# Audio tower on eight cores: one root chain of 40 columns in steps 2 to 4, and the first weights centred by a TensorE product

## The chip, the cores and the metric

One Trainium2 chip, eight cores, one launch. Each core computes its own slice of the positions (47 of 374 per batch row, one more as padding) of all eight batch rows; the cores don't talk to each other. The metric is the device time of the slowest core, in microseconds. Engines: TensorE (PE; PEld are its weight loads), VectorE (DVE), ScalarE (ACT), GpSimd (POOL), SyncE (SP, which here issues loads).

## The reference, cut to what matters

```python
h = x[:, None, :]                                   # 8 x 1 x 120000 samples
for w, g, b, s in zip(conv_ws, ln_gs, ln_bs, strides):
    h = conv1d(h, w, s)                             # layer 0: 10 taps, stride 5; then 3,3,3,3,2,2 taps, stride 2
    h = gelu(layernorm_over_channels(h) * g + b)    # 128 channels
out = layernorm(h) @ proj_w + proj_b                # 192
h = out + attention(layernorm(out))                 # 12 heads, normed values as queries and keys
h = h + experts(layernorm(h))                       # top 2 of 8 experts, and a shared one
```

The layer norm of layer 0 needs the variance over the 128 channels of each position. The kernel never forms those channels for it. With w0 centred over its channels, the sum of squares of a position is the quadratic form of its ten samples with the Gram matrix of the centred weights, x' (w0' w0) x. The samples are then scaled by one over the root, and layer 0's convolution gives normed channels at once. The other layers take their sums of squares from the convolution's result (bn_stats); their weights are centred too, so that the mean is zero.

## The kernel before, in words

**Tiling.** A core's samples are cut into six steps of 4096 layer-0 positions, each in eight chunks of 512 columns. A window tile holds 80 rows (2 halves x 10 taps x 4 chunks) by 512 columns; the same windows come from memory a second time, turned (128 positions x 4 blocks x 80). The layers behind follow in the same step or one later, in four groups: G0 and G1 are layer 1, G2 is layer 2, G3 is layers 3, 4 and 5 (from steps 2, 3 and 4 on). UNITS (line 59) is the written order of the sixteen units of 512 columns in a step; every engine works through it.

**Around one unit.** TensorE convolves into Y (line 606, in f16 high and low parts), VectorE takes statistics (L872), a chain of seven operations for one over the root (rsqrt_ops, L778, lines 782 to 790, the fourth and fifth with two instructions each), and scales (L888); TensorE turns the result (L628); ScalarE does the gelu with gain and bias (L1086) and the f16 high part (L408); POOL, at some places VectorE, subtracts for the low part (L444), which the next convolution waits for.

**The windows of a step g** (Gram part). gram_z on TensorE (L552): windows by Gram matrix, four blocks, into a PSUM bank. gram_q on VectorE (L821): times the turned windows. gram_rsqrt_ops (L823): the sum over taps (L828), 32 columns; the root chain on 32 columns, each operation behind a wait for the one before; then the scaled windows (L838). gram_turn on TensorE (L559) turns them back, gram_scale on VectorE (L855, L857) makes their high and low halves, and three transfers by SP stack these for layer 0 (layer0, L632; L650). In the opening layer 0's first four units take the halves directly (L643 to L646). The next step's layer 0 uses what this step's Gram part made; windows -1 and 0 are both made in the opening.

**Steps 2 to 4** are those in which group G3 is active and windows are still made. norm(G3, n, True) (L897) weaves the two chains: from the second operation of the group's chain on it puts one operation of the window's chain behind each operation of the group's, and behind each scale.

**The opening.** SP issues, in order: the front constants (mask and w0, L472), the turned windows of -1 (L452), the row-wise copies of w0 (L484), windows 0, layer 1's weights, turned windows 0, the other weights. ScalarE's queue issues windows -1 and then identity and gains ("lasting", L1067). VectorE centres w0 (L804 to L806); TensorE turns it (L536) once the identity is there; VectorE copies it out, spread to 80 columns (L808); TensorE multiplies it by itself (L539); VectorE masks the product (L813), which is the Gram matrix. Behind that VectorE takes the row means (L815, L816) for a chain on POOL and ScalarE that makes the stacked weights of layer 0 (L1166 to L1178). Then gram_q(-1), the means of layer 1's weights (L938, L939, behind a wait for their load), gram_rsqrt(-1), gram_q(0), gram_scale(-1), centring and splitting layer 1's weights, gram_rsqrt(0).

TensorE fills its waits there with products of a cleared tile, 512 columns each (start_busy, L530); the counts are written by hand:

```python
START_FILL = {"loads": 6, "expanded": 1, "masked": 2, "roots": 4, "scaled": 3}
...
            gram_z(-1)
            gram_z(EARLY_GRAM)
            start_busy("roots")
            gram_turn(-1)
            start_busy("scaled")
```

"loads" stands before the wait for the constants, "expanded" behind L536, "masked" behind L539, "roots" behind the second Gram product, "scaled" behind the first turn of scaled windows.

Of the kernel before, what the change touches and what calls it, by code (L numbers as in the profile page):

```python
# [12 lines left out]
ALU = mybir.AluOpType  # L13
# [25 lines left out]
FRONT_SIZES = {"mask": XROWS, "w0": CH, "w0_rows": QUAD * CH, "take_high": 1}  # L39
# [48 lines left out]
GRAM_OPS, GRAM_FROM = ROOT_OPS + 1, 1  # L88
# [9 lines left out]
START_FILL = {"loads": 6, "expanded": 1, "masked": 2, "roots": 4, "scaled": 3}  # L98
# [129 lines left out]
def conv_tower(nc, d, keep):  # L228
# [3 lines left out]
    with ctx:  # L232
# [11 lines left out]
        w0 = front[0:TAPS[0], FRONT["w0"]]  # L244
# [4 lines left out]
        w0sum = sb("w0_sum", [TAPS[0], 1])  # L249
        w0c = sb("w0_centred", [TAPS[0], CH])  # L250
# [29 lines left out]
        roots = {k: [sb(f"rsqrt_{k}_{n}", [128, w]) for n in range(3)] for k, w in (("g", 8), ("x", 32))}  # L280
# [19 lines left out]

        consts_in = sem("consts_in")
# [7 lines left out]
        w0_centred = sem("w0_centred")  # L309
# [159 lines left out]
        def _(sp):  # L469
            small = slice(0, FRONT["w0"].stop)  # L470
# [12 lines left out]
            load_turned_on(sp, -1)  # L483
# [42 lines left out]
        def _(pe):  # L526
# [37 lines left out]
            start_busy("roots")  # L564
            gram_turn(-1)
# [212 lines left out]
        def rsqrt_ops(tiles, source, n, at=0):  # L778
# [3 lines left out]
            yield lambda: v.tensor_scalar(x, source, 0.0, EPS_SUM, ALU.max, ALU.add)  # L782
# [7 lines left out]
            yield lambda: v.scalar_tensor_tensor(y1, a, NEWTON2[1], y0, ALU.add, ALU.mult)  # L790

        @block.vector
        def _(dve):
            done = [0]

            def chained(ins):
# [10 lines left out]
            dve.wait_ge(w0_turned, 1)  # L807
            nc.vector.tensor_copy(  # L808
                w0x[:].rearrange("p (j k q) -> p j k q", j=HALF, q=QUAD),
                GB[:, 0:TAPS[0]].unsqueeze(1).unsqueeze(3).to_broadcast([128, HALF, TAPS[0], QUAD]),  # L810
            ).then_inc(w0_expanded, 1)
# [11 lines left out]
            def gram_rsqrt_ops(g):  # L823
                dve.wait_ge(q_ready, g + 2)
                base = GRAM_OPS * (g + 1)
                bank = gram_bank(g)
                sums = bank[:, SUMS_AT:SUMS_AT + 32]
                yield nc.vector.reduce_sum(sums.rearrange("p (a q) -> p a q", q=QUAD),  # L828
                                           bank[:, 0:WIN_BLOCKS * XROWS].rearrange("p (a k q) -> p a q k", k=TAPS[0], q=QUAD),
                                           AX.X).then_inc(gram_link, 1)  # L830
                for n, op in enumerate(rsqrt_ops(gram_root[g], sums, 32)):
                    dve.wait_ge(gram_link, base + n + 1)
                    yield op().then_inc(gram_link, 1)
                dve.wait_ge(gram_link, base + GRAM_OPS)
# [7 lines left out]
            def gram_rsqrt(g):  # L842
                for _ in gram_rsqrt_ops(g):
                    pass
# [52 lines left out]
            def norm(g, s, and_gram=False, begun=False):  # L897
# [6 lines left out]
                for n, op in enumerate(rsqrt_ops(group_root[g], every_square, 8)):  # L904
                    norm_links[g][0] += 1
                    op().then_inc(link[g], 1)
                    if n >= GRAM_FROM:
                        next(gram, None)
                    dve.wait_ge(link[g], norm_links[g][0])
                for b in range(2):  # L910
                    scale(g, s, b)
                    next(gram, None)
                for _ in gram:
                    pass
# [1222 lines left out]
```

## Time and profile before

| | us |
|---|---|
| runs shown | 257.63 median of three (257.0 to 259.05) |
| the profiled execution, its own time | 258.09 |
| its span, slowest of eight cores (core 1) | 256.3 |
| spans of the eight cores | 254.0 to 256.3 |
| busy on core 1: PE, DVE, ACT, POOL | 233.0, 204.2, 164.2, 141.4 |

All rows below are of the profiled execution; times are microseconds from the first instruction of the core that is named. "xN" at the end of a timeline row says how many like instructions stand in it, and its second number is from the start of the first to the end of the last. The bracket gives the idle time of the engine just before, and what ended it. Ends of matmuls are modelled, so their starts are the better measure. A stage row gives its bounds and length, the busy time of each engine with the number of instructions, and then TensorE's granted clock as a share of full speed (0.50 is the low of its two levels), the share of the DMA engines and GB/s; a stage of step 2 reaches from that step's Gram product to the next one's.

### The profile page before, as it was taken

To read this page: it belongs to the slowest core of one execution; us is meant where nothing else is said; L and a number is where in the kernel's file an instruction comes from. 1 tells how busy PE (TensorE), PEld (TensorE's weight loads), DVE (VectorE), ACT (ScalarE), POOL (GpSimd) and SP (SyncE) were. 2 spreads that over 40 slices of the span, in tenths; PEclk is the share of its full clock that TensorE was granted. 3 is DMA by queue.
4 is the path that set the end of the run, shared out by engine and by line. 5 is a ranking of instruction groups with operands and counts; after the bars stand their busy time and mean duration, and the time that the engine had idled before them with its cause. 6 is when DMAs were issued, how large, how long until landed. Compare 5 with 4: busy or idle time off the path is not lost. (4 is left out here: it accounts for less than half of the span.)

```text
span 256.3 us, 7045 instructions; the slowest of 8 cores (254.0 to 256.3 us)
## 1 busy us (share of the span) xinstructions
PE 233.0 (91%) x2645; PEld 182.1 (71%) x2645; DVE 204.2 (80%) x701; ACT 164.2 (64%) x309; POOL 141.4 (55%) x166
## 2 busy tenths in 40 slices
PE   5989998998899999999998998799898997889994
PEld 1636967987799899889977997464444674746673
DVE  1688689989897888889875998977568968867975
ACT  2117697499478949877895763558165697645440
POOL 3605679569848958786986754393970050003341
PEclk9999999999999999999999999999999999579999
DMA  6601150033024003001700000000000000000001
GB/s 143 192 19 60 38 164 1 28 95 97 18 67 136 0 22 118 0 9 35 207 9 4 4 3 0 0 4 0 0 3 0 0 4 3 3 0 3 0 3 47
DMA packets 8395, 9.84 MB, mean 38 GB/s; under 512 B 1981, under 2 KB 7048, under 8 KB 8360
## 3 DMA queue, kind: packets, MB, share of 16 engines
q1 hardware_dynamic: 8120, 9.15, 13.0%
q8 instruction: 21, 0.34, 0.6%
q10 hardware_dynamic: 240, 0.24, 0.3%
q14 instruction: 14, 0.11, 0.2%
HBM read 7.73 MB, written 0.29 MB: 31 GB/s over the span
## 5 line engine op out<-in xcount | busy, mean ns | idle before, releaser
L444 POOL TENSOR_TENSOR act<-gelu,act 128x512 f16<-128x512 f32 (+2 forms) x91 | 94.8, 1050 | 45.5 <-ACT act L408 34.6
L606 PE MATMUL Y<-conv_w_high,act 128*128 128x128 f16 x1104 | 105.2, 221 | 4.1 <-POOL act L444 3.4
L606 PE MATMUL Y<-conv_w_low,act 128*128 128x128 f16 x552 | 97.1, 220 | 0.0
L606 PEld LDWEIGHTS Y<-conv_w_high,act 128*128 128x128 f16 x1104 | 88.4, 99 | 7.8 <-POOL act L444 5.9
L1086 ACT ACTIVATE gelu<-E,ident_and_gains,gain_scaled 128x512 f32<-128x512 f32 (+2 forms) x91 | 68.4, 758 | 40.0 <-PE E L650 21.5
L606 PEld LDWEIGHTS Y<-conv_w_low,act 128*128 128x128 f16 x552 | 54.6, 99 | 3.6 <-issue 0.3
L408 ACT ACTIVATE act<-gelu 128x512 f16<-128x512 f32 (+2 forms) x81 | 48.8, 610 | 0.8 <-POOL act L436 0.6
L872 DVE BATCH_NORM_STATS2 stats<-Y 128x6 f32<-128x256 f32 x96 | 36.5, 421 | 8.2 <-PE Y L606 7.7
L628 PE MATMUL E<-ident_and_gains,scaled 128*128 128x128 f32 x186 | 28.8, 276 | 3.2 <-DVE scaled L888 2.9
L888 DVE TENSOR_TENSOR scaled<-Y,rsqrt_g 128x512 f32<-128x512 f32 (+3 forms) x49 | 30.6, 659 | 0.8
L2005 POOL TENSOR_TENSOR hidden_low<-hidden,hidden_high 128x384 f16<-128x384 f32 x9 | 8.4, 930 | 34.5 <-ACT hidden_high L1724 34.5
L628 PEld LDWEIGHTS E<-ident_and_gains,scaled 128*128 128x128 f32 x186 | 20.4, 141 | 7.0 <-DVE scaled L888 4.8
L650 PE MATMUL E<-windows_stacked,w_stacked 120*128 120x512 f16 x44 | 17.3, 394 | 2.1 <-ACT gelu L1086 1.9
L656 PE MATMUL Y<-conv_w_high 128*128 128x512 f16 (+1 forms) x64 | 14.7, 369 | 0.0
L1086 ACT ACTIVATE E<-E,ident_and_gains,gain_scaled 128x512 f32<-128x512 f32 (+2 forms) x9 | 5.1, 595 | 11.8 <-PE E L628 11.8
L1724 ACT ACTIVATE hidden_high<-hidden 128x384 f16<-128x384 f32 x9 | 4.7, 522 | 9.6 <-DVE hidden L1920 9.6
L1384 PE MATMUL bank<-conv_w_high 128*128 128x512 f16 x40 | 10.4, 402 | 0.0
L656 PEld LDWEIGHTS Y<-conv_w_high 128*128 128x128 f16 x64 | 6.1, 99 | 5.7 <-issue 0.5
L406 DVE CAST act<-gelu 128x512 f16<-128x512 f32 x10 | 5.2, 521 | 4.7 <-POOL act L436 4.6
L530 PE MATMUL Y<-idle_work 128*128 128x512 f16 x16 | 7.8, 630 | 1.2 <-DVE idle_work L802 1.2
L1995 POOL TENSOR_TENSOR values_and_one<-values_as_they_come,attn_scale 128x576 f32<-128x576 f32 x1 | 1.1, 1147 | 13.4 <-DVE values_normed_halves L1843 13.4
L1929 DVE SCALAR_TENSOR_TENSOR resid<-bank,cw,resid 128x192 f32<-128x192 f32 x24 | 8.3, 411 | 0.1
(421 smaller groups left out, 437.0 us busy)
## 6 DMA issues: line engine op xcount, KB each, us to landing
windows_stacked<-windows_high_low SPq DMA_DIRECT2D x33, 40.0 KB
raw<-in_w SPq DMA_DIRECT2D x6, 192.0 KB, 2.9
raw<-in_w SPq DMA_DIRECT2D x12, 96.0 KB, 2.6
windows_turned<-in_windows_turned SPq DMA_DIRECT2D x6, 160.0 KB, 2.6
raw<-in_w SPq DMA_DIRECT2D x3, 288.0 KB, 4.2
windows<-in_windows SPq DMA_DIRECT2D x5, 160.0 KB, 2.6
conv_w<-in_wconv SPq DMA_DIRECT2D x1, 640.0 KB, 7.9
conv_w<-in_wconv SPq DMA_DIRECT2D x2, 192.0 KB, 6.4
```

The lines of the kernel that those rows point to most:

```text
L408: ins = nc.scalar.activation(dst, src, ACT.Copy)
L444: ins = ops.tensor_tensor(act_cols(layer, 1, col, cols, s), gelu_place(u, n)[:, c:c + cols], act_cols(layer, 0, col, cols, s), ALU.subtract)
L606: last = nc.tensor.matmul(Y[YPAIR[g]][:, n, :], src[:, part, c:c + 255:2], wt_part[:, w + tap, :], start=(k == 0), stop=(k == 3 * taps - 1))
L628: last = nc.tensor.transpose(E[bank_of(u, n)][:, t * 128:t * 128 + 128], T[YPAIR[g]][:, place, :], ident[:])
L650: nc.tensor.matmul(E[bank_of(u, n)][:], W0P[:, c % 4, :], S[:, c // 4, :], start=True, stop=True)\
L656: nc.tensor.matmul(dst, WH[:, 0, :], WH[:, 0:tiles, :].rearrange("p t c -> p (t c)"), start=True, stop=True)
L872: made = nc.vector.bn_stats(stats[:, p, :], pair)
L888: nc.vector.tensor_tensor(T[YPAIR[g]][:, p, :], Y[YPAIR[g]][:, p, :], group_root[g][5][:, p].unsqueeze(2).to_broadcast([128, len(places), ...
L1086: ins = nc.scalar.activation(gelu_place(u, n)[:, c:c + cols], E[bank_of(u, n)][:, c:c + cols], ACT.Gelu, scale=gain_s[:, layer:layer + 1], ...
L1384: nc.tensor.matmul(B[7][:], WH[:, 0, :], WH[:, 0:COLS // CH, :].rearrange("p t c -> p (t c)"), start=True, stop=True)
L1929: ins = v.scalar_tensor_tensor(h0[:, g, :], pair(out_banks(n), g), cw[:, g, e:e + 1], h0[:, g, :], ALU.mult, ALU.add)
L2005: nc.gpsimd.tensor_tensor(UL[:, n, :], U[n % 2][:], UH[:, n, :], ALU.subtract).then_inc(S["hid_low"], 1)
```

## The change

Two parts. In steps 2 to 4 the two woven chains become one: the sum over taps moves in front of the second half's statistics, one chain runs over 40 columns (8 of the group, 32 of the windows), whose first operation reads its two parts from two places and whose last writes them to two; then come the group's two scales, and the scaled windows behind them. In the opening the host lays out w0 already spread to 80 columns and a matrix of identity minus 1/128; their product on TensorE is the centred, spread w0, which VectorE copies out. The turned windows of -1 move from SP's queue to ScalarE's, in front of the identity and gains, and TensorE waits for the identity only at the first turn of scaled windows. The means of layer 1's weights move behind gram_rsqrt(-1) and gram_q(0). The counts of idle products change.

```diff
-FRONT_SIZES = {"mask": XROWS, "w0": CH, "w0_rows": QUAD * CH, "take_high": 1}
+FRONT_SIZES = {"mask": XROWS, "w0x": XROWS, "centre": CH, "w0_rows": QUAD * CH, "take_high": 1}
-START_FILL = {"loads": 6, "expanded": 1, "masked": 2, "roots": 4, "scaled": 3}
+START_FILL = {"loads": 4, "expanded": 1, "masked": 1, "roots": 6, "scaled": 2}
...
+        joint_root = root_tiles("gx", spare, 7 * CH, 40)
...
-            small = slice(0, FRONT["w0"].stop)
+            small = slice(0, FRONT["centre"].stop)
-            load_turned_on(sp, -1)
...
-            pe.wait_ge(lasting_in, 16)
-            pe.wait_ge(w0_centred, 1)
-            nc.tensor.transpose(GB[:, 0:TAPS[0]], w0c[:], ident[0:TAPS[0], 0:TAPS[0]]).then_inc(w0_turned, 1)
+            pe.wait_ge(consts_in, 16)
+            nc.tensor.matmul(GB[:, 0:XROWS], centre_channels, w0x_raw, start=True, stop=True).then_inc(w0_turned, 1)
...
             start_busy("roots")
+            pe.wait_ge(lasting_in, 16)
             gram_turn(-1)
...
-            yield lambda: v.tensor_scalar(x, source, 0.0, EPS_SUM, ALU.max, ALU.add)
+            yield lambda: [v.tensor_scalar(x[:, c:c + w], source, 0.0, EPS_SUM, ALU.max, ALU.add) for c, w, source in sources][-1]
...
-            yield lambda: v.scalar_tensor_tensor(y1, a, NEWTON2[1], y0, ALU.add, ALU.mult)
+            yield lambda: [v.scalar_tensor_tensor(dst, a[:, c:c + w], NEWTON2[1], y0[:, c:c + w], ALU.add, ALU.mult)
+                           for c, w, dst in results or [(0, n, y1)]][-1]
...
+            dve.wait_ge(w0_turned, 1)
+            nc.vector.tensor_copy(w0x[:], GB[:, 0:XROWS]).then_inc(w0_expanded, 1)
             dve.wait_ge(consts_in, 16)
-            chained(nc.vector.reduce_sum(w0sum[:], w0, AX.X))
-            chained(nc.vector.tensor_scalar(w0sum[:], w0sum[:], -1.0 / CH, None, ALU.mult))
-            nc.vector.tensor_tensor(w0c[:], w0, w0sum[:].to_broadcast([TAPS[0], CH]), ALU.add).then_inc(w0_centred, 1)
...
+            def norm_with_windows(s):
+                first_statistics(G3, s)
+                sums = gram_sums(s)
+                if half_tiles(G3, s, 1):
+                    dve.wait_ge(y_ready[G3], half_count(G3, s, 1))
+                    statistics(G3, s, half_tiles(G3, s, 1), link[G3], norm_links[G3])
+                dve.wait_ge(gram_link, gram_links[0])
+                for op in rsqrt_ops(joint_root, [(0, 8, every_square), (8, 32, sums)], 40,
+                                    results=[(8, 32, gram_root[s][5]), (0, 8, group_root[G3][5])]):
+                    norm_links[G3][0] += 1
+                    op().then_inc(link[G3], 1)
+                    dve.wait_ge(link[G3], norm_links[G3][0])
+                for b in range(2):
+                    scale(G3, s, b)
+                scale_windows(s)
...
             gram_q(-1)
+            gram_rsqrt(-1)
+            gram_q(EARLY_GRAM)
             dve.wait_ge(w1_in, 16)
             chained(centre_mean(first))
-            gram_rsqrt(-1)
-            gram_q(EARLY_GRAM)
             gram_scale(-1)
...
-                if active(G3, n):
-                    norm(G3, n, n <= GRAM_LAST)
+                if active(G3, n) and n <= GRAM_LAST:
+                    norm_with_windows(n)
+                elif active(G3, n):
+                    norm(G3, n)
...
             load_windows_on(act, -1)
+            load_turned_on(act, -1)
             act.dma_start(lasting[:], d["lasting"]).then_inc(lasting_in, 16)
...
-    front[:TAPS[0], FRONT["w0"]] = w0t
+    front[:, FRONT["w0x"]] = w0t.T[:, rows % 40 // 4]
+    front[:, FRONT["centre"]] = np.eye(CH) - 1.0 / CH
```

## Rows read from the trace of the kernel before

**Rows 1.** The cores: span and mean granted clock.
```profile
core 0: 255.4 us, clock 0.960
core 1: 256.3 us, clock 0.980
```

**Rows 2.** Stage of core 1: length, then busy PE, PEld, DVE, ACT, POOL.
```profile
59.13:81.95 22.82, 21.53 (x309) 19.75 (x310) 20.31 (x75) 17.45 (x29) 17.89 (x21) 1.00 0.27 79
```

**Rows 3.** Timeline, PE: the Gram product of step 1, core 0, then core 1.
```profile
35.26 1.02 PE L552 MATMUL gram_bank<-gram,windows 80*128 80x80 f32 x8
...
36.27 1.09 PE L552 MATMUL gram_bank<-gram,windows 80*128 80x80 f32 x8
```

**Rows 4.** Timeline, DVE, core 1, opening: start, length, line, tiles.
```profile
4.21 0.27 DVE L804 TENSOR_REDUCE w_sum<-front_constants 10x1 f32<-10x128 f32 x1 [3.07 <-DMA front_constants<-in_front]
...
6.76 0.24 DVE L813 TENSOR_TENSOR gram<-gram_bank,front_constants 80x80 f32<-80x80 f32 x1 [0.64 <-PE gram_bank L539]
...
9.24 0.50 DVE L821 TENSOR_TENSOR gram_bank<-gram_bank,windows_turned 128x320 f32<-128x320 f32 x1 [1.45 <-PE gram_bank L552]
...
11.02 0.50 DVE L828 TENSOR_REDUCE gram_bank<-gram_bank 128x32 f32<-128x320 f32 x1
11.55 0.20 DVE L782 TENSOR_SCALAR gram_bank<-gram_bank 128x32 f32<-128x32 f32 x1
...
13.37 0.49 DVE L838 TENSOR_TENSOR windows_scaled<-windows_turned,gram_bank 128x320 f32<-128x320 f32 x1
...
15.03 0.69 DVE L855 CAST windows_high_low<-gram_bank 80x512 f16<-80x512 f32 x1 [0.76 <-PE gram_bank L559]
```

**Rows 5.** Timeline, PE, core 1, opening.
```profile
5.56 0.27 PE L536 MATMUL gram_bank<-ident_and_gains,w_centred 10*128 10x10 f32 x1 [1.62 <-DMA ident_and_gains<-in_lasting]
...
6.17 0.55 PE L539 MATMUL gram_bank<-w_expanded 128*80 128x80 f32 x2
...
7.37 1.83 PE L552 MATMUL gram_bank<-gram,windows 80*128 80x80 f32 x8
...
10.70 1.91 PE L530 MATMUL Y<-idle_work 128*128 128x512 f16 x4
13.91 1.08 PE L559 MATMUL gram_bank<-ident_and_gains,windows_scaled 128*80 128x128 f32 x4 [1.30 <-DVE windows_scaled L838]
...
24.91 0.31 PE L606 MATMUL Y<-conv_w_low,act 128*128 128x128 f16 x1
```

**Rows 6.** Core 0, opening: high half, second turn, one stage.
```profile
15.99 0.69 DVE L855 CAST windows_high_low<-gram_bank 80x512 f16<-80x512 f32 x1 [0.76 <-PE gram_bank L559]
...
21.65 0.63 PE L559 MATMUL Y<-ident_and_gains,windows_scaled 128*80 128x128 f32 x4 [0.77 <-DVE windows_scaled L838]
...
7.60:17.80 10.20, 6.63 (x21) 3.69 (x22) 7.29 (x20) 1.25 (x3) 4.37 (x4) 0.50 0.36 108
```

**Rows 7.** DMA issues: KB each, us from issue to landing.
```profile
front_constants<-in_front SPq DMA_DIRECT2D x1, 256.5 KB, 5.1
windows<-in_windows ACTq DMA_DIRECT2D x1, 160.0 KB, 3.6
```

**Rows 8.** Timeline, DVE, core 1, step 3: group chain, scale, scaled windows.
```profile
84.67 0.17 DVE L782 TENSOR_SCALAR Y<-stats 128x8 f32<-128x8 f32 x1
...
86.76 0.68 DVE L888 TENSOR_TENSOR scaled<-Y,rsqrt_g 128x512 f32<-128x512 f32 x1
...
88.01 0.49 DVE L838 TENSOR_TENSOR windows_scaled<-windows_turned,gram_bank 128x320 f32<-128x320 f32 x1
```

**Rows 9.** Timeline, PE, core 1: waits behind the group's scale, steps 2 and 3.
```profile
67.30 0.23 PE L606 MATMUL Y<-conv_w_high,act 128*128 128x128 f16 x1 [0.76 <-POOL act L444]
...
87.50 0.66 PE L628 MATMUL E<-ident_and_gains,scaled 128*128 128x128 f32 x4 [0.31 <-DVE scaled L888]
...
89.43 0.38 PE L628 MATMUL E<-ident_and_gains,scaled 128*128 128x128 f32 x2
90.04 0.23 PE L606 MATMUL Y<-conv_w_high,act 128*128 128x128 f16 x1 [0.23 <-POOL act L444]
```

More of the change, by code:

```diff
@@ L87 @@
 ROOT_OPS = 7
-GRAM_OPS, GRAM_FROM = ROOT_OPS + 1, 1
 GRAM_LAST = STEPS - 2
@@ L243, in conv_tower @@
         mask = front[0:XROWS, FRONT["mask"]]
-        w0 = front[0:TAPS[0], FRONT["w0"]]
+        w0x_raw, centre_channels = front[:, FRONT["w0x"]], front[:, FRONT["centre"]]
         w0_rows = front[0:SROWS, FRONT["w0_rows"]].rearrange("p (q c) -> p q c", q=QUAD)
@@ L279, in conv_tower @@
         stats = sb("stats", [128, 4, BN])
-        roots = {k: [sb(f"rsqrt_{k}_{n}", [128, w]) for n in range(3)] for k, w in (("g", 8), ("x", 32))}
+        roots = {k: [sb(f"rsqrt_{k}_{n}", [128, w]) for n in range(3)] for k, w in (("g", 8), ("x", 32), ("gx", 40))}
         Y = [ps(f"Y{k}", [128, 8, CH]) for k in range(2)]
@@ L308, in conv_tower @@
         gains_ready = sem("gains_ready")
-        w0_centred = sem("w0_centred")
         w0_turned = sem("w0_turned")
@@ L821, in gram_q, with gram_sums, scale_windows @@
                 nc.vector.tensor_tensor(z, z, XT[(g + 1) % 2][:], ALU.mult).then_inc(q_ready, 1)
-            def gram_rsqrt_ops(g):
-                dve.wait_ge(q_ready, g + 2)
-                base = GRAM_OPS * (g + 1)
+            gram_links = [0]
+            def gram_sums(g):
                 bank = gram_bank(g)
                 sums = bank[:, SUMS_AT:SUMS_AT + 32]
[L828 to L834, printed above, removed]
+                dve.wait_ge(q_ready, g + 2)
+                gram_links[0] += 1
+                nc.vector.reduce_sum(sums.rearrange("p (a q) -> p a q", q=QUAD),
+                                     bank[:, 0:WIN_BLOCKS * XROWS].rearrange("p (a k q) -> p a q k", k=TAPS[0], q=QUAD),
+                                     AX.X).then_inc(gram_link, 1)
+                return sums
+            def scale_windows(g):
                 if g >= 0:
@@ L842, in gram_rsqrt @@
             def gram_rsqrt(g):
-                for _ in gram_rsqrt_ops(g):
-                    pass
+                sums = gram_sums(g)
+                for op in rsqrt_ops(gram_root[g], [(0, 32, sums)], 32):
+                    dve.wait_ge(gram_link, gram_links[0])
+                    gram_links[0] += 1
+                    op().then_inc(gram_link, 1)
+                dve.wait_ge(gram_link, gram_links[0])
+                scale_windows(g)
             def gram_scale(g):
@@ L895, in first_statistics, with norm @@
                 statistics(g, s, half_tiles(g, s, 0), link[g], norm_links[g])
-            def norm(g, s, and_gram=False, begun=False):
+            def norm(g, s, begun=False):
                 if not begun and half_tiles(g, s, 0):
@@ L902, in norm @@
                     statistics(g, s, half_tiles(g, s, 1), link[g], norm_links[g])
-                gram = gram_rsqrt_ops(s) if and_gram else iter(())
-                for n, op in enumerate(rsqrt_ops(group_root[g], every_square, 8)):
+                for op in rsqrt_ops(group_root[g], [(0, 8, every_square)], 8):
                     norm_links[g][0] += 1
                     op().then_inc(link[g], 1)
-                    if n >= GRAM_FROM:
-                        next(gram, None)
                     dve.wait_ge(link[g], norm_links[g][0])
@@ L911, in norm @@
                     scale(g, s, b)
-                    next(gram, None)
-                for _ in gram:
-                    pass
+            def norm_with_windows(s):
[4 more added lines that the diff above has]
+                    statistics(G3, s, half_tiles(G3, s, 1), link[G3], norm_links[G3])
+                dve.wait_ge(gram_link, gram_links[0])
+                for op in rsqrt_ops(joint_root, [(0, 8, every_square), (8, 32, sums)], 40,
[6 more added lines that the diff above has]
+                scale_windows(s)
             def norm_half_ops(g, s, b, links, made):
@@ L919, in norm_half_ops @@
                 statistics(g, s, half_tiles(g, s, b), links, made)
-                for op in rsqrt_ops(group_root[g], every_square[:, 4 * b:4 * b + 4], 4, 4 * b):
+                for op in rsqrt_ops(group_root[g], [(0, 4, every_square[:, 4 * b:4 * b + 4])], 4, 4 * b):
                     made[0] += 1
```

9 lines of the change are left out of this document (1 added, 8 removed).

## The prediction

> **What bounds the kernel now.** I read the cores' spans first, then one core cut into stages, then the opening on VectorE and on TensorE, last the stretch around the joint chain. The slowest core needs 256.3 us [rows 1]; the execution took 258.09, so 1.8 us lie around the span. It is 0.46 above the median of the runs, 257.63, and I work in its own time. The stage row shows what rules the middle: in step 2 TensorE is busy 21.53 of 22.82 us, VectorE 20.31 [rows 2]. A VectorE edit counts there only where TensorE waits for VectorE. The opening is another matter. The Gram product of step 1 starts at 35.26 on core 0 and 36.27 on core 1 [rows 3]; taken from the spans [rows 1], 220.1 and 220.0 remain. What the opening gains or loses on the slowest core reaches the end nearly whole.
>
> In the opening the chain is serial and no engine is full. On core 1 the constants land and VectorE starts centring w0 at 4.21; TensorE turns it at 5.56, having waited for the identity; L813 masks the Gram matrix at 6.76; the first Gram product begins at 7.37; VectorE multiplies it at 9.24 (0.50) but sums only at 11.02, because the means of layer 1's weights (L938, L939) stand between; scaled windows at 13.37; their f16 high half at 15.03 [rows 4, 5]. TensorE is at the low level: four idle products of 512 columns take 1.91 us, the last 0.63 long, so 0.427 apart, which is 1.2 GHz, and the convolution's products at 24.91 still last 0.31, not the 0.23 of later ones [rows 5, 9]. (Core 1's granted clock reads 1.00 before its first record, so I go by durations.) Core 0 is granted 0.50 from 7.6 to 17.8; its second turn, at 21.65, takes 0.63 where core 1's first takes 1.08, so it is high by then [rows 5, 6]. From its high half (15.99) to its step-1 product are 19.27 us; on core 1 36.27 - 15.03 = 21.24. The 1.97 between them is the price of the low clock through layer 0 and into the first convolution.
>
> **The opening, step by step, on core 1.**
> *Constants.* The first load grows from 208 to 288 columns of 128 rows, 104 to 144 KB. Behind it the turned windows (160 KB) leave SP's queue for ACT's, in front of the identity and gains; what stands after them on SP is issued one issue earlier, the identity one later. That is now needed first by the turn of scaled windows, past 12 us, so it holds nothing. All loads share one stream: from the first windows (0.74 + 3.6 = 4.34) to the row weights (1.64 + 5.1 = 6.74) [rows 7] 160 + 72 + 256.5 KB arrive in 2.4 us, 204 KB per us. 40 KB more cost 0.2; small and windows share, so up to 0.3, and I take 0.3: constants at 4.5. The row weights, in the same stream, come 0 to 0.3 later.
> *Product.* Removed: the three centring operations and the wait for the identity. Added: an f32 product of 128x128 by 128x80. The trace has none. Below it lies L536, about 0.3 to VectorE's copy, above it L539, 0.59 from start to L813. I take 0.6, the nearer in size; then the copy, 0.3, and L539, 0.59: L813 at 6.0 (6.76 before). The idle products behind L539 go from two to one, 0.43 less; the two held the Gram product at 7.37 where the mask was ready at 7.0. So it starts at 6.35, 1.0 earlier, and L821 at 8.25 (1.87 behind it, as now).
> *Weights behind the chain.* L828 follows L821 by 0.53: 8.8 (11.02 before). L838 2.35 later: 11.1, done 11.6.
> *TensorE.* The first window's Gram products last 1.83 with the tail of the last, 0.2, so the second's can follow after 1.6, and what stands behind those after 1.6 more: 6.35 to 9.6. Then six idle products instead of four, 6 x 0.427 = 2.56, until 12.2. So TensorE, not VectorE, is late next: the turn starts at 12.2, 0.6 after its input, the high half 1.12 later (13.91 to 15.03), at 13.3 instead of 15.03. The moved means (1.25 with their wait) fit in between. In return TensorE has no hole from 6.4 to layer 0, where now it idles 1.30 before the turn.
> *Clock.* Core 0 rose after a stretch that began with turn and idle products and ran on; the new block of idle products, turn and idle products is longer. I take it that every core is high before or soon after layer 0 starts, and so 19.3 from high half to step 1: 32.6 on core 1. A core whose windows and row weights land later, as on core 0, where the high half is 0.96 later, gets 13.3 + 0.5 and 33.1, for only the landing of the windows stays in its chain. The slowest core is then at 33.1, not 36.27: **-3.2 us**.
>
> **The joint chain, steps 2 to 4.** Now two chains are woven. One of 32 columns alone takes 1.82 (11.55 to 13.37) [rows 4]; the group's, woven, 2.09 (84.67 to 86.76), and the windows are scaled 3.34 after its start [rows 8]. The joint chain: an operation of 8 columns takes 0.17, of 32 0.20 [rows 4, 8], so 40 take 0.01 more, seven links 0.07: 1.89. First and last operation are split in two; an unlinked neighbour I price at 0.1, half of its duration: 2.09 in all. In front of it now stands the sum (0.50), 0.42 of it beyond what the second half's statistics cover: scale at 87.18 instead of 86.76, **+0.42**; windows at 88.2, +0.2. In step 2 there is no second half to cover, so +0.5. TensorE's turn that waits for this scale (87.50) comes as much later. But the next wait covers it: the two turns from 89.43 issue 0.11 apart, so TensorE is ready at 89.65 and waits for POOL until 90.04, 0.39 [rows 9]. So step 3 costs 0.03. Step 4 has three such turns, 0.28 of cover: +0.14. Step 2 has at least 0.76: 0. Behind it on VectorE stand the next statistics and the high/low pair, which wait for TensorE anyway. I take **+0.15** for all three; the ends are -0.1 (a link of 40 no dearer than a woven one) and +1.3 (0.5 + 0.42 + 0.42, no cover).
>
> The rows show what weaving bought: alone, the sum, the 32-column chain and the group's (1.82 less 0.03 on each of seven links, 1.6) would take 3.9; woven they took 3.34 with two scales among them. The Trainium skill, VectorE: DVE Perf Modes, section The DRAIN you can't avoid, says that a semaphore between instructions costs nothing extra, since the pipe drains either way. By it weaving buys nothing, and 19 instructions that become 12 free about 7 x 0.18 = 1.3 us of VectorE a step; it is a rival below.
>
> Sum: 258.09 - 3.2 + 0.15 = 255.04, rounded **255.0**, 2.6 under the median.
>
> **The rivals.**
> *Clock late.* On one core or more the rise falls behind the start of the first convolution, as on core 1 now. For: it differs by core [rows 5, 6]. Against: the longer unbroken block. Price up to the 1.97 above: 255.9 to 257.0; I say 256.4.
> *Joint chain not covered.* The cover is thin, and POOL or ScalarE may come later with it: 255.0 + 1.1 = 256.1.
> *Opening swallowed.* A later landing, or the row weights' chain on POOL, holds layer 0: about 257.6, no change. Against: spans move with starts [rows 1, 3].
> *VectorE gains.* If links turn out free and VectorE's work shorter, the group's scale comes earlier, and TensorE's wait of 0.31 before the turn [rows 9] goes in steps 3 and 4, with the 0.15: 254.3. Against: the 3.34 above.
> *Slower: the clock falls again.* With layer 0 done early and fast TensorE idles before the second turn; it waits 0.77 there on core 0 already [rows 6]. If the grant drops in that hole and stays low as for the 10.2 us of [rows 6], convolutions run at half speed. A microsecond at the low level costs 0.28 (1.97 over the at least 7.1 by which core 1 was low longer, 24.91 against 17.8) to 0.48 (all of it products): at 0.38 the 3.2 are gone after 8.4 us, and 10.2 give 255.0 + 3.9 = 258.9. Against: core 0 stayed high through just such a hole. The Trainium skill, TensorE: Matmul & The Clock Gate, section HAM oscillation — how this bites in real kernels, says that waits between bursts of products throttle the engine again; by that rule it would be this rival.
>
> **How the numbers follow.** A measurement of this kernel can tell about 1% (2.6 us) from no change, so faster means under 255.05. Chances: forecast 0.55, own range 254.0 to 255.9 (landings 0 to 0.6 later, joint -0.1 to +0.5), 0.33 of it under the bound; VectorE gains 0.07; late clock 0.17; joint uncovered 0.10; swallowed 0.05; clock falls 0.06. Faster: 0.33 + 0.07 = 0.40. Slower: the last, 0.06. The rest, 0.54, within 1%. The range reaches from 253.8, below the VectorE case, to 257.0, the end of the late clock; left out are the last rival, the swallowed one and a little below.
>
> **What would show it.** Right: L813 near 6.0, high halves at 13.3 to 13.8, step-1 products near 33 on all cores, 220 us from there to the end; the group's scale some 2.5 behind its statistics in steps 2 to 4, and Gram products of steps 1 to 4 still 22.8 apart. Wrong: first convolutions with products of 0.31 for more than 3 us on any core (clock); steps over 23.1 (joint chain); constants after 4.8; a step-1 product that doesn't follow its high half by about 19.3.

## The result and the profile after

The changed kernel takes 255.40 us in the median of 6 runs (254.9 to 255.77); the kernel before, in 6 runs beside it, 257.94. The ratio is 0.9896, 95% interval 0.9871 to 0.9920: 1% faster, with the whole interval under 1. The profiled execution took 254.9 us.

The cores' spans after the change (core, span, mean granted clock); all eight lie between 252.5 and 253.1, where two of them stood 0.9 apart in [rows 1]:

```profile
core 0: 252.8 us, clock 0.980
core 1: 253.1 us, clock 0.986
```

VectorE in the opening of core 1 (timeline: start, length, line, tiles), to be laid beside [rows 4]:

```profile
5.89 0.24 DVE L802 COPY w_expanded<-gram_bank 128x80 f32<-128x80 f32 x1 [4.75 <-PE gram_bank L532]
6.85 0.24 DVE L805 TENSOR_TENSOR gram<-gram_bank,front_constants 80x80 f32<-80x80 f32 x1 [0.72 <-PE gram_bank L535]
...
9.18 0.50 DVE L813 TENSOR_TENSOR gram_bank<-gram_bank,windows_turned 128x320 f32<-128x320 f32 x1 [1.03 <-PE gram_bank L548]
9.71 0.50 DVE L822 TENSOR_REDUCE gram_bank<-gram_bank 128x32 f32<-128x320 f32 x1
...
12.06 0.49 DVE L831 TENSOR_TENSOR windows_scaled<-windows_turned,gram_bank 128x320 f32<-128x320 f32 x1
...
14.22 0.69 DVE L853 CAST windows_high_low<-gram_bank 80x512 f16<-80x512 f32 x1 [0.53 <-PE gram_bank L555]
```

The masked Gram matrix (L805, 6.85) is no earlier than before (6.76). What is earlier comes behind it: the sums follow the multiplication by 0.53 instead of 1.78, and the windows are scaled 1.31 earlier. TensorE on the same core, beside [rows 5]:

```profile
5.13 0.72 PE L532 MATMUL gram_bank<-front_constants 128*128 128x80 f32 x2 [2.05 <-DMA front_constants<-in_front]
...
7.14 2.00 PE L548 MATMUL gram_bank<-gram,windows 80*128 80x80 f32 x8
...
10.64 2.77 PE L527 MATMUL Y<-idle_work 128*128 128x512 f16 x6
13.20 0.91 PE L555 MATMUL gram_bank<-ident_and_gains,windows_scaled 128*80 128x128 f32 x4
...
19.88 0.64 PE L555 MATMUL Y<-ident_and_gains,windows_scaled 128*80 128x128 f32 x4 [0.79 <-DVE windows_scaled L831]
20.35 0.22 PE L603 MATMUL Y<-conv_w_high,act 128*128 128x128 f16 x1
...
33.08 0.46 PE L548 MATMUL gram_bank<-gram,windows 80*128 80x80 f32 x3
```

The turn at 13.20 waits for nothing that VectorE does: the six idle products end there, so the hole of 1.30 is gone. The first convolution's products last 0.22, not 0.31, and the Gram product of step 1 is at 33.08 instead of 36.27 [rows 3]. Core 0, the stage that stood at 0.50 in [rows 6], and TensorE's products in it:

```profile
7.60:17.80 10.20, 9.76 (x37) 5.13 (x36) 7.95 (x25) 3.37 (x7) 4.26 (x5) 1.00 0.34 96
```

```profile
9.98 2.77 PE L527 MATMUL Y<-idle_work 128*128 128x512 f16 x6
...
14.54 0.38 PE L640 MATMUL E<-windows_high_low,w_first_high 80*128 80x512 f16 x1
14.75 0.38 PE L641 MATMUL E<-windows_high_low,w_first_low 80*128 80x512 f16 x1
```

TensorE is busy for 9.76 of these 10.20 us, where it was for 6.63 before. The 1.00 is not to be read as a high clock from 7.6 on, for time ahead of a core's first clock record counts as full: the six idle products start 0.43 apart (12.54 - 9.98 over six), as at 1.2 GHz, and only layer 0's products start 0.21 apart. On every core the record of the granted clock begins with its rise to the high level, at 13.4 to 14.4. From the high half to the step-1 product all eight cores need 18.86 to 18.89 us; before it was 19.27 to 21.29.

In the middle, step 2 of core 1 is as long as in [rows 2], 22.82, with 0.50 less VectorE:

```profile
56.09:78.91 22.82, 21.54 (x310) 19.80 (x311) 19.81 (x68) 17.44 (x29) 17.90 (x21) 1.00 0.25 72
```

Step 3 of core 1, the joint chain on VectorE, then TensorE behind it, beside [rows 8, 9]; the step's Gram product is at 78.91 here and at 81.95 before:

```profile
81.15 0.50 DVE L822 TENSOR_REDUCE gram_bank<-gram_bank 128x32 f32<-128x320 f32 x1
...
82.02 0.17 DVE L779 TENSOR_SCALAR Y<-stats 128x8 f32<-128x8 f32 x1
82.10 0.19 DVE L779 TENSOR_SCALAR Y<-gram_bank 128x32 f32<-128x32 f32 x1
82.32 0.20 DVE L780 TENSOR_SCALAR rsqrt_gx<-Y 128x40 int32<-128x40 int32 x1
82.56 0.21 DVE L781 TENSOR_TENSOR Y<-Y,rsqrt_gx 128x40 f32<-128x40 f32 x1
82.80 0.21 DVE L782 SCALAR_TENSOR_TENSOR Y<-Y,rsqrt_gx 128x40 f32<-128x40 f32 x1
82.92 0.19 DVE L783 TENSOR_TENSOR rsqrt_gx<-Y,rsqrt_gx 128x40 f32<-128x40 f32 x1
...
84.03 1.02 DVE L886 TENSOR_TENSOR scaled<-Y,rsqrt_g 128x512 f32<-128x512 f32 x2
84.96 0.48 DVE L831 TENSOR_TENSOR windows_scaled<-windows_turned,gram_bank 128x320 f32<-128x320 f32 x1
```

```profile
84.77 0.66 PE L625 MATMUL E<-ident_and_gains,scaled 128*128 128x128 f32 x4 [0.63 <-DVE scaled L886]
...
86.71 0.38 PE L625 MATMUL E<-ident_and_gains,scaled 128*128 128x128 f32 x2
87.00 0.23 PE L603 MATMUL Y<-conv_w_high,act 128*128 128x128 f16 x1
```

Counted from the Gram product, the scale comes at 5.12 instead of 4.81, TensorE's turn at 5.86 instead of 5.55 with a wait of 0.63 instead of 0.31. The convolution starts at 8.09 in both: the wait for POOL ahead of it (0.23 by the bracket in [rows 9], 0.39 by the starts of the turns) covers the whole delay, and the bracket after shows none.

### The profile page after: what moved, and what is told of

Its sections match the earlier page's. It is cut to its first block and busy times, and to the rows that moved or that the text cites. A ratio compares the mean times of both kernels' runs of the same rounds, so it can differ in the third digit from the quotient of the medians.

```text
span 253.1 us, 7020 instructions; the slowest of 8 cores (252.5 to 253.1 us)
## 1 busy us (share of the span) xinstructions
PE 227.3 (90%) x2644; PEld 179.3 (71%) x2644; DVE 202.3 (80%) x677; ACT 163.8 (65%) x309; POOL 141.4 (56%) x166
## 5 line engine op out<-in xcount | busy, mean ns | idle before, releaser
L603 PE MATMUL Y<-conv_w_high,act 128*128 128x128 f16 x1104 | 103.9, 219 | 3.4 <-POOL act L442 2.9
L603 PE MATMUL Y<-conv_w_low,act 128*128 128x128 f16 x552 | 96.0, 219 | 0.0
L1396 PE MATMUL bank<-conv_w_high 128*128 128x512 f16 x40 | 9.6, 379 | 0.0
L2007 POOL TENSOR_TENSOR values_and_one<-values_as_they_come,attn_scale 128x576 f32<-128x576 f32 x1 | 1.1, 1147 | 13.4 <-DVE values_normed_halves L1855 13.4
L1865 DVE TENSOR_TENSOR weights_turned_low<-bank,weights_turned_high 128x336 f16<-128x336 f32 x12 | 5.9, 505 | 2.6 <-ACT bank L1701 2.5
```

The costliest lines, as they stand in the source:

```text
L603: last = nc.tensor.matmul(Y[YPAIR[g]][:, n, :], src[:, part, c:c + 255:2], wt_part[:, w + tap, :], start=(k == 0), stop=(k == 3 * taps - 1))
L1396: nc.tensor.matmul(B[7][:], WH[:, 0, :], WH[:, 0:COLS // CH, :].rearrange("p t c -> p (t c)"), start=True, stop=True)
L1865: v.tensor_tensor(unit_weights(1, n), unit_scores(n), unit_weights(0, n), ALU.subtract).then_inc(S["p_low"], 1)
```

## The experiments

In each group the kernels shared a chip and the runs of the kernel before. Times of before in the three groups: 258.23 (17 runs), 258.54 (17), 258.14 (13).

**1. The two halves alone.** The kernel before with the joint chain only:

```diff
-                if active(G3, n):
-                    norm(G3, n, n <= GRAM_LAST)
+                if active(G3, n) and n <= GRAM_LAST:
+                    norm_with_windows(n)
...
```

> The joint chain of 40 columns in steps 2 to 4, the opening as in the kernel before. Theory A (the opening carries all, the joint chain is covered): no change, 257.9 within 0.5, ratio 0.998 to 1.002; the group's scale starts 0.3 to 0.5 us later behind its statistics in steps 2 to 4, and the Gram products of steps 2 to 4 stay 22.82 and 22.75 apart. Theory B (not covered): 0.4 us a step, 259.0, steps over 23.1. Theory C (links cost nothing, VectorE gains): 0.3 us less a step, 257.3.

Measured: 258.45 us, ratio 1.0008 (0.9988 to 1.0027); on core 1 the group's scale comes 5.12 behind step 3's Gram product, as in the changed kernel, and the Gram products stay 22.82 and 22.75 apart. And the changed kernel with the two woven chains of before, that is with the opening alone:

```diff
-                if active(G3, n) and n <= GRAM_LAST:
-                    norm_with_windows(n)
-                elif active(G3, n):
-                    norm(G3, n)
+                if active(G3, n):
+                    norm(G3, n, n <= GRAM_LAST)
...
```

> The opening of the changed kernel whole, the woven chains of before in steps 2 to 4. Theory A: as the changed kernel, 255.4, ratio about 0.990, step-1 Gram products at 32.3 to 33.1 on all cores and 220 us from there to the end. Theory B (the joint chain costs and hides part of the gain): 254.3. Theory C (the joint chain brings part of the gain): 256.0 or more.

Measured: 255.28, ratio 0.9891 (0.9868 to 0.9915). The opening is the whole gain; the joint chain shows neither cost nor gain (its interval reaches from 0.3 us less to 0.7 more). The profile of the opening alone showed something else. On cores 0 and 1 the clock rose at 12.4 and 12.6 and fell again at 19.2 and 19.4; core 0, by windows (PEclk is the third number from the end), and TensorE there:

```profile
12.40:19.20 6.80, 4.54 (x21) 1.57 (x20) 6.35 (x19) 3.75 (x6) 2.47 (x3) 1.00 0.23 69
19.20:22.60 3.40, 3.40 (x27) 3.02 (x28) 3.29 (x6) 1.70 (x4) 1.78 (x2) 0.51 0.04 12
```

```profile
19.10 0.98 PE L554 MATMUL Y<-ident_and_gains,windows_scaled 128*80 128x128 f32 x4 [0.86 <-DVE windows_scaled L828]
19.88 0.31 PE L602 MATMUL Y<-conv_w_high,act 128*128 128x128 f16 x1
```

Behind a wait of 0.86 most of the second turn and the first convolution run at 1.2 GHz (0.98 and 0.31, where core 1 of the changed kernel shows 0.64 and 0.22); core 1 of this run falls likewise behind a wait of 0.79. From high half to step 1 these two cores need 20.1, the six others, with waits of 0.78 to 0.87 in the same place, 18.87: 1.23 for 3.4 us, 0.36 for each, and they set the span.

**2. The order of the means.** The changed kernel with the means of layer 1's weights ahead of the first root chain again:

```diff
             gram_q(-1)
+            dve.wait_ge(w1_in, 16)
+            chained(centre_mean(first))
             gram_rsqrt(-1)
             gram_q(EARLY_GRAM)
-            dve.wait_ge(w1_in, 16)
-            chained(centre_mean(first))
```

> The changed kernel with the means of layer 1's weights ahead of the first root chain again, as before; product, loads, idle products and joint chain as in the changed kernel. Theory A (the order of the means carries the gain: it opens and closes the hole of TensorE ahead of the turn): the masked Gram matrix stays near 6.1, but the windows' sums come 0.7 to 1.3 later, high halves at 14.3 to 15.3, TensorE has a hole of 0.7 to 1.5 ahead of the turn, and on at least one core the clock rises after 16; step-1 products at 33.5 to 35.5; time 256.3 to 257.6. Rival B (the earlier Gram matrix by the product carries it): high halves near 13.5, time 255.2 to 255.8. Rival C (with the longer block of idle products the hole is filled, and only the landing of layer 1's weights counts): high halves later by the landing, but the clock up by 15 on every core, time 255.8 to 256.5.

Measured: 258.39 us, ratio 0.9999 (0.9985 to 1.0013): this one move undoes the whole gain, more than theory A gave it. VectorE and TensorE of its slowest core, 5:

```profile
9.06 0.50 DVE L813 TENSOR_TENSOR gram_bank<-gram_bank,windows_turned 128x320 f32<-128x320 f32 x1 [0.47 <-PE gram_bank L548]
11.19 0.55 DVE L947 TENSOR_REDUCE conv_w_sum<-conv_w 128x3 f32<-128x384 f32 x1 [1.62 <-DMA conv_w<-in_wconv]
...
11.98 0.50 DVE L822 TENSOR_REDUCE gram_bank<-gram_bank 128x32 f32<-128x320 f32 x1
```

```profile
10.52 2.77 PE L527 MATMUL Y<-idle_work 128*128 128x512 f16 x6
14.96 1.05 PE L555 MATMUL gram_bank<-ident_and_gains,windows_scaled 128*80 128x128 f32 x4 [1.67 <-DVE windows_scaled L831]
...
23.23 0.31 PE L603 MATMUL Y<-conv_w_high,act 128*128 128x128 f16 x1
```

VectorE stands 1.62 for the landing of layer 1's weights with the sums queued behind; TensorE then has a hole of 1.67, and the convolution at 23.23 still runs at the low level. Over the cores, high halves are at 14.25 to 17.00, and from there to step 1 it takes 18.9 to 21.1.

The counterpart keeps the order and takes the other part of the opening back: w0 centred on VectorE, turned by TensorE, the loads as before, the counts of idle products and the joint chain as in the changed kernel.

```diff
...
-            nc.tensor.matmul(GB[:, 0:XROWS], centre_channels, w0x_raw, start=True, stop=True).then_inc(w0_turned, 1)
+            nc.tensor.transpose(GB[:, 0:TAPS[0]], w0c[:], ident[0:TAPS[0], 0:TAPS[0]]).then_inc(w0_turned, 1)
...
```

> The changed kernel with w0 centred on VectorE and turned as before, and the loads in the old order and size; the order of VectorE's opening, the counts of idle products and the joint chain stay as changed. Theory A' (the changed trace: Gram matrix masked only 0.1 us earlier on the mean of the cores, since the larger first load took back what the product saved): the product and its loads are worth 0.1 to 0.4 us, 255.5 to 255.8. Theory P (as predicted): they are worth 0.7 to 1.0, 256.1 to 256.4, high halves near 14.3.

Measured: 255.98, ratio 0.9910 (0.9884 to 0.9935), between the two forecasts. The first Gram product is at 6.96 in the mean of the cores, 6.42 in the changed kernel. By the medians product and loads are worth 0.6 to 0.7 us where the order is right (255.40, and 255.28 for the opening alone, which shared this run's group), but the intervals overlap, so this is not shown. By the run above they are worth next to nothing where the order isn't right: there the sums wait for the landing of the weights. In the profiled execution the clock of core 6 fell again, as in run 1 (20.11 from high half to step 1). What was not run is the new order alone on the kernel before, with its own counts.

**3. Chain or clock.** The kernel of the means ahead, with the hole filled:

```diff
-START_FILL = {"loads": 4, "expanded": 1, "masked": 1, "roots": 6, "scaled": 2}
+START_FILL = {"loads": 4, "expanded": 1, "masked": 1, "roots": 10, "scaled": 2}
```

> The kernel of the means ahead with 10 idle products instead of 6 in the hole ahead of the turn. Theory A (of what the old order costs, one part is the chain, which waits for the landing of layer 1's weights, and one part the clock, which falls or rises late for the hole): high halves as there or up to 0.3 later, the slowest at 16.0 to 17.0, but high half to step-1 product 18.8 to 19.3 on every core instead of up to 21.1, the slowest step-1 product at 35.0 to 36.0 instead of 36.9; time 257.0 to 257.8 against 258.4. Rival B (the clock hangs on something else, on the time at which the work begins): high half to step 1 still up to 21 on some cores, time 258.2 to 258.8.

Measured: 257.02, ratio 0.9957 (0.9935 to 0.9979), as theory A had it. Core 5 again, TensorE:

```profile
10.74 3.56 PE L527 MATMUL Y<-idle_work 128*128 128x512 f16 x10
15.35 0.61 PE L555 MATMUL gram_bank<-ident_and_gains,windows_scaled 128*80 128x128 f32 x4 [1.05 <-DVE windows_scaled L831]
...
22.12 0.22 PE L603 MATMUL Y<-conv_w_high,act 128*128 128x128 f16 x1
```

High halves are as late as in the unfilled kernel (15.65 in the mean, 15.46 there), but seven cores need 18.87 to 18.90 from there and the eighth, on which the clock fell ahead of the turn and rose again only at 19.15, 19.31. Between the two orders lie 3 us (258.39 against 255.42, the changed kernel in the same group). The filled kernel ran in another group; by medians it is 1.4 under the unfilled one, by the ratios to before 1.1. So 1.1 to 1.4 are the clock's, and the 1.6 to 1.9 left are the chain's, with what the clock still costs on single cores.

**4. The idle products.** The changed kernel with the counts of before:

```diff
-START_FILL = {"loads": 4, "expanded": 1, "masked": 1, "roots": 6, "scaled": 2}
+START_FILL = {"loads": 6, "expanded": 1, "masked": 2, "roots": 4, "scaled": 3}
```

> The changed kernel with the old counts of idle products (6, 1, 2, 4, 3). Theory A (the block of idle products raises the clock): high halves 0.4 to 0.7 us earlier, but the granted clock rises later on some cores, their step-1 Gram products follow the high half by 20 us or more, slowest core near 33.5 to 34, 255.9 to 256.5. Rival (the counts only hold the turn): step-1 products near 32.2 on all cores, 254.7.

Measured: 255.20 (4 runs), ratio 0.9889 (0.9861 to 0.9917); high halves 0.4 earlier in the mean (13.29), high half to step 1 at 18.87 to 19.44, the longest on a core whose clock rose 1.3 behind the start of layer 0 (15.55). The time lies between the two forecasts: the longer block isn't needed for the rise, though without it the rise is a little less even. Then none behind the Gram products and the first turn:

```diff
-START_FILL = {"loads": 4, "expanded": 1, "masked": 1, "roots": 6, "scaled": 2}
+START_FILL = {"loads": 4, "expanded": 1, "masked": 1, "roots": 0, "scaled": 0}
```

> The changed kernel with no idle products behind the Gram products and behind the first turn (6 and 2 become 0). Theory A (the clock needs TensorE's activity ahead of layer 0, however it is cut): the turn comes up to 0.6 earlier on cores where TensorE was late (high half 13.0 to 13.4), but the clock rises after 16 on most cores, some after 20, high half to step-1 product 20 to 21.3 instead of 18.9; time 256.3 to 258. Rival B (the idle products do nothing for the clock now that the chain is shorter): step-1 products 0.2 to 0.5 earlier, time 254.8 to 255.3.

Measured: 256.50, ratio 0.9925 (0.9901 to 0.9949), as theory A had it. Core 7:

```profile
12.32 1.05 PE L555 MATMUL gram_bank<-ident_and_gains,windows_scaled 128*80 128x128 f32 x4 [1.84 <-DVE windows_scaled L831]
...
14.86 0.63 PE L641 MATMUL E<-windows_high_low,w_first_low 80*128 80x512 f16 x1
...
20.84 0.31 PE L603 MATMUL Y<-conv_w_high,act 128*128 128x128 f16 x1
```

High halves come 0.4 earlier (13.34), yet layer 0 and the second turn run at 1.2 GHz on every core (the clock rises at 20.7 to 23.8), and from high half to step 1 it takes 19.9 to 21.0. So a block is needed, and four products do as well as six in most executions.

**5. The second hole.** Four idle products ahead of the second turn:

```diff
...
             layer0(QUAD, 0)
+            start_busy("second")
             gram_turn(EARLY_GRAM)
```

> The changed kernel with four more idle products, 128 rows by 512 columns, between layer 0 of the fifth unit and the second turn, where TensorE waits about 1.0 us for the scaled windows. Theory A (on single cores the clock falls in or behind this hole at 19, for 3.4 us, 1.2 us dearer, and such a core sets the time in about half of the executions): no core falls between 17 and 23, every high half to step-1 product is 18.7 to 19.0, time 254.8 to 255.1, 0.2 to 0.5 under the changed kernel. Rival B (the falls have another cause, earlier on): falls still come on one core in ten or so, time as the changed kernel, 255.2 to 255.5. Slower: on a core at the low level four products last 1.7, 0.7 longer than the hole: 255.6 to 256.

Measured: 255.12 us, ratio 0.9874 (0.9853 to 0.9896). Its control, the changed kernel unaltered:

> The changed kernel itself, as the measure beside the three others of this call: 255.0 to 255.7 in the median; cores with a mean granted clock near 0.973 instead of 0.980 to 0.986 in one execution of two, and these 1.0 to 1.3 us longer than the rest.

Measured: 255.42, ratio 0.9885 (0.9866 to 0.9905). The 0.3 between them lies inside the intervals; the falls do not. Every execution gives each core's mean granted clock. In the traces five cores fell so (two in run 1, one in run 2, two in run 6); they read 0.973 to 0.977, where cores whose clock rose in the opening and stayed up read 0.980 or more. Of the changed kernel's 96 cores in 12 executions ten read 0.970 to 0.977; of the 40 here none. Neither of the changed kernel's two profiled executions holds such a core, so that those ten fell like the five is inferred from their mean clocks. Core 0 of this kernel:

```profile
18.39 1.03 PE L527 MATMUL Y<-idle_work 128*128 128x512 f16 x4
19.41 0.64 PE L555 MATMUL Y<-ident_and_gains,windows_scaled 128*80 128x128 f32 x4
19.88 0.22 PE L603 MATMUL Y<-conv_w_high,act 128*128 128x128 f16 x1
```

The same products with the counts of before:

```diff
-START_FILL = {"loads": 4, "expanded": 1, "masked": 1, "roots": 6, "scaled": 2}
+START_FILL = {"loads": 6, "expanded": 1, "masked": 2, "roots": 4, "scaled": 3, "second": 4}
```

> The four idle products ahead of the second turn with the counts of idle products of the kernel before (6, 1, 2, 4 and 3). High halves 0.3 to 0.5 earlier on most cores (13.0 to 13.5), as with these counts alone, one or two later where GpSimd or a landing is late; if the four products keep the clock from falling: high half to step 1 18.8 to 19.0 on every core, time 254.7 to 255.1. If the shorter block ahead of the turn lets the clock rise only behind it: single cores at 19.3 to 20.1, time 255.2 to 255.6.

Measured: 256.49, ratio 0.9927 (0.9899 to 0.9955), from 254.53 to 257.23, above both forecasts. The fastest of its six executions is the fastest of the study, but in four the slowest core was 1.8 to 2.7 us longer than in that one. In the profiled one two cores rose at 4.3 and fell as in [rows 6]; core 7:

```profile
7.60:14.40 6.80, 5.97 (x20) 3.65 (x21) 6.12 (x19) 1.25 (x3) 4.38 (x4) 0.50 0.60 171
```

The two cores of that kind read 0.966 here. That execution was a good one, so what the long cores did is not seen in a trace, nor whether cores of the other executions that read 0.970 to 0.978 fell behind the second turn in spite of the four products. With 6 and 2 idle products no execution of the changed kernel, of the four products ahead of the second turn, or of the two kernels below took over 255.94 us (28 executions).

**6. A narrower first load.** The weights go as 10 columns, 109 KB instead of 144, the product is 10 wide, and VectorE's copy expands:

```diff
-FRONT_SIZES = {"mask": XROWS, "w0x": XROWS, "centre": CH, "w0_rows": QUAD * CH, "take_high": 1}
+FRONT_SIZES = {"mask": XROWS, "w0": TAPS[0], "centre": CH, "w0_rows": QUAD * CH, "take_high": 1}
...
-            nc.tensor.matmul(GB[:, 0:XROWS], centre_channels, w0x_raw, start=True, stop=True).then_inc(w0_turned, 1)
+            nc.tensor.matmul(GB[:, 0:TAPS[0]], centre_channels, w0_raw, start=True, stop=True).then_inc(w0_turned, 1)
...
```

> The changed kernel with the first weights sent as 10 columns instead of 80: the front load has 218 columns (109 KB instead of 144), the product is 10 wide, and the expansion to 80 is made by the copy, as before. Theory A (the 40 KB more cost the 0.27 us by which the constants land later, and the wide product 0.2): constants at 4.1 to 4.2 in the mean, masked Gram matrix 0.3 to 0.45 earlier than in the changed kernel (5.7 to 5.85 in the mean), high halves 0.2 to 0.4 earlier; time 254.9 to 255.2 where no clock falls. Rival B (the landing is ruled by its place in the stream and not by its size, or TensorE's idle products and GpSimd's chain of the row weights are late next): mask at most 0.2 earlier, high halves unchanged, time 255.2 to 255.6.

Measured: 255.54, ratio 0.9890 (0.9871 to 0.9910): the mask came as theory A had it, the time as rival B. The mask is 0.46 earlier in the mean (5.67 against 6.13), the slowest high half is not (14.37). Core 2, where it stands:

```profile
6.14 1.99 PE L548 MATMUL gram_bank<-gram,windows 80*128 80x80 f32 x8
8.88 2.00 PE L548 MATMUL Y<-gram,windows 80*128 80x80 f32 x8 [0.74 <-DMA windows<-in_windows]
10.67 2.77 PE L527 MATMUL Y<-idle_work 128*128 128x512 f16 x6
13.23 1.03 PE L555 MATMUL gram_bank<-ident_and_gains,windows_scaled 128*80 128x128 f32 x4
```

The first Gram product is early, but the second windows' product, ahead of the idle products and the turn, waits for its load. And on two cores, 4 and 6, the clock fell again (20.1 from high half to step 1); core 6 is the slowest of this execution. Of the 40 cores in five executions seven read 0.973 to 0.977. Both together:

```diff
...
+            start_busy("second")
...
-FRONT_SIZES = {"mask": XROWS, "w0x": XROWS, "centre": CH, "w0_rows": QUAD * CH, "take_high": 1}
+FRONT_SIZES = {"mask": XROWS, "w0": TAPS[0], "centre": CH, "w0_rows": QUAD * CH, "take_high": 1}
...
```

> The narrow front load together with the four idle products ahead of the second turn. If both gains hold and add: no core's clock falls between 17 and 23, high half to step 1 18.8 to 18.9, the slowest step-1 product at 32.2 to 32.7; time 254.5 to 254.9, under both kernels. If the row weights' chain or the idle products are late next: as with the idle products alone, 255.0 to 255.2.

Measured: 255.13, ratio 0.9876 (0.9855 to 0.9896), 254.57 to 255.94: as with the four products alone, not the 254.5 to 254.9 of two gains that add, and again no core under 0.980 (0 of 48). In the profiled execution the second windows' landing is late on the slowest core, 3 (their product starts at 8.71). The four products ahead of the second turn are the best version by their median, though not by more than the interval.

## Why the prediction was right, and where it wasn't

The time, 255.04 for the profiled execution against 254.9, is in part luck. I had the slowest core's step-1 product at 33.1, and it was at 33.08, but out of three misses that cancel: on that core, 1, the high half was 0.92 later than my 13.3, the way from there 0.44 shorter than my 19.3, and the 0.5 that I allowed for a core with late windows was not needed. The joint chain's 0.15 was nothing. By my own signs one spoke against me: constants after 4.8 (5.09 on core 1).

*Constants and product: too early.* I had the mask at 6.0 on core 1; it was at 6.85. The landing took 5.09 there, not 4.5. In the mean over the cores it was 4.37 against 4.10, the 0.3 of the sum, but executions of one kernel differ by 0.2 and cores by 0.9, and I set the mean's price on one core. The product took 0.76 to VectorE's copy, not 0.6, and the way from landing to mask, 1.49 in my sum, 1.76. The gain that I expected came from core 1, where the identity landed late; in the mean the mask moved by 0.11 only.

*Weights behind the chain: as worked out.* 0.53 to the sums, 2.35 to the scaled windows, both to the hundredth. Run 2 shows that without this step nothing is gained, and that with it and the new counts most of the gain stays when product and loads are taken back; run 4 shows that the counts are not what it hangs on. I had it as one of several.

*TensorE late next: right.* From the first Gram product to the turn 6.06 (5.85 in the sum), and the idle products end last. On core 5 the landing of the second windows decides instead, as it does in run 6:

```profile
8.79 1.99 PE L548 MATMUL Y<-gram,windows 80*128 80x80 f32 x8 [0.55 <-DMA windows<-in_windows]
```

High halves came at 13.43 to 14.22, not 13.3 to 13.8: late on core 1 by what the mask was late, on core 5 by the second windows.

*Clock: right in its outcome, half wrong in its reason.* It was high ahead of layer 0 on seven cores and 0.12 behind its first product on core 2, and the rest took 18.87, not 19.3: 0.4 better, as the mask was worse. 19.27 was core 0's, whose clock rose only at 17.8, 1.8 behind its high half [rows 6]. But the longer unbroken block isn't needed: four products did it nearly as well (run 4), and ten with a hole behind them left the clock up on seven cores of eight (run 3). With none the rise was late on every core (run 4), and with six and a hole ahead of the turn (0.93 to 1.99) the first convolution was still at the low level on four cores, though not on four others with holes of 0.48 to 3.23 (run 2). So TensorE needs work between Gram product and turn, and the order of the means is what made that stretch short. Whether the six products buy evenness (run 5) is open; a trace of a long core is missing.

*The joint chain: 0.15 too dear.* Chain 2.01 against 2.09, the group's scale 0.31 late instead of 0.42, and all of it covered by the wait for POOL in step 3. Steps 2 and 4 cost nothing either: the Gram products of steps 2 to 4 stay 22.82 and 22.75 apart, and from step 4's to the end of core 1 it is 151.4 (151.6 before). The 0.39 that I took from the starts of the turns, not the 0.23 of the bracket, was the cover. The rival in which VectorE gains fell too: seven instructions and 0.50 us fewer, no time. Operations joined by a semaphore start 0.22 to 0.24 apart, unjoined neighbours 0.08 to 0.12 (82.02 and 82.10, 82.80 and 82.92). By the Trainium skill, VectorE: DVE Perf Modes, section The DRAIN you can't avoid, the semaphore would cost nothing extra; at this size the rows show about 0.1 for each, and they decide.

*The clock that falls again: a rival that is true on single cores.* I gave it 8.4 us to matter and set core 0 against it, which had stayed high through such a hole. It falls for 3.4 us, which costs 1.2; by the mean clocks it does so on one core in ten of the changed kernel, and such a core is the slowest in five of twelve executions: their median is 255.72, that of the seven others 255.2. The Trainium skill, TensorE: Matmul & The Clock Gate, section HAM oscillation — how this bites in real kernels, tells of a kernel whose engine is throttled again in each wait for a load between two bursts. Those waits are longer than the bursts; run 1 shows falls behind a single short one, of 0.79 and 0.86, on two cores, while six kept the clock through the same wait.

Which core falls is not shown, but the traces sort by one figure: the time from the clock's rise to the second turn. The five cores that fell start the turn 6.5 to 7.0 us behind their rise, and each fell 6.8 behind it. Of the 55 other cores of all traces on which TensorE waited as long there (0.7 or more) with the clock up, none has its turn in that stretch: 52 have it 3.0 to 6.4 behind the rise, three 7.2 to 8.4. So a core whose clock rises early for its turn seems to be the one that falls. This was read off afterwards; no run shifts the rise to test it.

## What to carry to other kernels

Where an opening is serial, look first for the instruction that stands in the chain for the sake of a load and not for its result: moving two such instructions was worth more than all arithmetic that was made faster, and if the faster arithmetic paid at all, it did so only with them out of the way. Where TensorE idles for a microsecond in a cold opening, count the wait twice, once for the chain and once for what the clock does behind it, and try idle products that end when the input comes. With eight cores the slowest one is the time, so a cost that strikes one core in ten came in half of the executions (six of twelve by the mean clocks).

## What was not expected of the hardware

A core's clock can fall for 3.4 us behind a wait of 0.86 or 0.79 while its neighbours keep it through waits of 0.78 to 0.87 (run 1). With 6 and 2 idle products ahead of it, four products of 512 columns in the wait left no core of 88 with a mean clock under 0.980, against 17 of 136 in the same two kernels without them. Landings of one and the same load spread over 0.9 us between the cores (4.16 to 5.09), three times the 0.27 by which 40 KB more moved the mean.
